# Query chunks in mixed tile order, two loads issued by ScalarE, and four queues written anew

## The chip, the cores and the metric

One Trainium2 chip; the kernel runs on 8 of its cores at once (two dies of four). The cores don't exchange anything: each has one batch entry. The metric is the device time of one launch in microseconds, which is that of the slowest core. Smaller is better.

## The reference

The block is a macaron layer over x of shape 8 x 256 x 256 (batch, sequence, width): half a feed-forward, attention, half a feed-forward, each with a layer norm ahead and a residual.

```python
x = x + 0.5 * ffn(layernorm(x), base_W, router_W, A, B, biases)
x = x + attn(layernorm(x), ...)
x = x + 0.5 * ffn(layernorm(x), base_W, router_W, A, B, biases)

def ffn(x, base_W, router_W, A, B, biases):          # 64 ranks, top 8, pairs share a logit
    logits = repeat(sigmoid(x @ router_W.T), 2) + biases
    gating = top8(logits) / sum(top8) * 8
    return x @ base_W.T + 2.0 * ((x @ A.T) * gating @ B.T)

def attn(x, ...):                                    # 16 heads, causal, S = 256
    q = rmsnorm(x @ w_qa.T, g_qa) @ w_qb.T           # 192 -> 16 x (128 + 64 rotary)
    ckv = x @ w_kva.T                                # 64 latent + 64 rotary, shared by the heads
    k, v = split(rmsnorm(ckv[:64], g_kva) @ w_kvb.T) # 16 x (128 + 128)
    scores = causal(([q, rope(q_pe)] @ [k, rope(k_pe)].T) * 192 ** -0.5)
    return (softmax(scores) @ v) @ w_o.T
```

## The kernel before

Each core has 256 rows, as two tiles of 128 (t = 0 and 1). Its work is cut into named stages, written `stage.t.i`, and a table ORDER (L61 to L110) has one list of words for each of TensorE, ScalarE, VectorE and GpSimd. Each engine goes through its list from first to last; where a stage needs another engine's result it waits on a semaphore, and everything behind it in the same list waits too. SyncE issues the 17 loads, one after the other (L290 to L306), and the two stores.

The first feed-forward (suffix f) runs norm, shift, turn_x (transposes to xT), route, gate (top 8), base, turn_h, lora, add. Attention follows on suffix q: norm, shift, turn_x_q (TensorE transposes, ScalarE copies to q_xT, L395), qkv (L799, four matmul passes of 320 columns), raw (VectorE multiplies by the gains gqs, L593), latents (transposes, ScalarE casts qlT, L407, VectorE makes its low part, L613), squares (ScalarE, L401, the sums for the norms), key_rotary (L604 to L607) and keys (L620, L623) for the shared key.

The weights of the queries are not used as they come. `absorb` multiplies the key weights into the non-rotary query weights (TensorE L827 in quarters of four heads, two parts each; ScalarE casts the high part, L418, VectorE makes the low part, L640, which raises `absorb_out`), and `rotary_w` splits the rotary weights into high and low parts (ScalarE L424, GpSimd L348). Both need loads: `qb_nope` (heads 0 to 3, 4 to 7, 8 to 15), `rotary_raw` (the same pieces) and `wk_raw`.

Then the queries come in chunks of four heads: chunk.t.c is quarter c of tile t, five matmuls of 512 columns into one PSUM bank (L861; it waits for `absorb_out` and `rotary_out` of its quarter). ScalarE evacuates the bank into qnat with the norm's factor (L437), VectorE and GpSimd apply the rotation (L659, L660; L355, L359), TensorE transposes the four heads (turn_q, L755) and ScalarE copies them out (L445). The bank that turn_q writes is also one of those that absorb uses. Before the change the chunk's number is n = 4 t + c: all of tile 0, then all of tile 1. The number sets which buffer is used and which count is waited for.

scores (L888), exps (L454), invert, scale_p, turn_p, values (L919) and project (L934, L937) are the attention proper; wvo (L842) multiplies value and output weights. The last feed-forward has suffix b. `fill` (L942) and `keep` (L947) are matmuls on a constant tile, whose result nobody reads.

Of the kernel before, what the change touches and what calls it, by code (L numbers as in the profile page):

```python
# [39 lines left out]

F32 = mybir.dt.float32
# [21 lines left out]
        fill.0.0 fill.0.1 fill.0.2 fill.0.3 fill.0.4 fill.0.5 fill.0.6 fill.0.7 fill.0.8 fill.0.9 fill.0.10  # L63
        turn_x_f.0.0 fill.0.11 turn_x_f.1.0 fill.0.12 route_f.0.0 fill.0.13 route_f.1.0 fill.0.14 base_f.0.0
        fill.0.15 base_f.1.0 turn_h_f.0.0 fill.0.16 fill.0.17 fill.0.18 lora_f.0.0 turn_h_f.1.0 absorb.0.0
        absorb.1.0 lora_f.1.0 fill.0.19 turn_x_q.0.0 gains.0.0 fill.0.20 fill.0.21 qkv.0.0 fill.0.22 fill.0.23
        fill.0.24 fill.0.25 latents.0.0 absorb.0.1 absorb.1.1 turn_x_q.1.0 chunk.0.0 qkv.1.0 chunk.0.1 keys.0.0
        absorb.0.2 absorb.1.2 absorb.0.3 absorb.1.3 turn_q.0.0 latents.1.0 chunk.0.2 scores.0.0 turn_q.0.1
        chunk.0.3 scores.0.1 turn_q.0.2 chunk.1.0 wvo.0.0 scores.0.2 turn_q.0.3 chunk.1.1 keys.1.0 turn_q.1.0
        scores.0.3 chunk.1.2 scores.1.0 turn_p.0.0 turn_q.1.1 chunk.1.3 turn_p.0.1 scores.1.1 values.0.0 wvo.0.1  # L70
        values.0.1 wvo.0.2 turn_p.0.2 scores.1.2 turn_q.1.2 turn_p.0.3 scores.1.3 wvo.0.3 values.0.2 values.0.3
        turn_p.1.0 turn_q.1.3 scores.1.4 scores.1.5 turn_p.1.1 project.0.0 turn_p.1.2 project.0.1 scores.1.6
# [6 lines left out]
        turn_x_f.0.0 turn_x_f.1.0 gate_f.0.0 gate_f.1.0 turn_h_f.0.0 turn_h_f.1.0 turn_x_q.0.0 gains.0.0
        rotary_w.0.0 absorb.0.0 squares.0.0 latents.0.0 rotary_w.0.1 absorb.0.1 turn_x_q.1.0 rotary_w.0.2  # L80
        chunk.0.0 rotary_w.0.3 keys.0.0 chunk.0.1 absorb.0.2 absorb.0.3 turn_q.0.0 chunk.0.2 latents.1.0
        turn_q.0.1 squares.1.0 chunk.0.3 exps.0.0 turn_q.0.2 chunk.1.0 exps.0.1 wvo.0.0 turn_q.0.3 chunk.1.1
        keys.1.0 turn_q.1.0 exps.0.2 chunk.1.2 turn_p.0.0 turn_q.1.1 exps.0.3 chunk.1.3 turn_p.0.1 exps.1.0
        wvo.0.1 turn_p.0.2 o.0.0 exps.1.1 turn_q.1.2 turn_p.0.3 wvo.0.2 wvo.0.3 exps.1.2 turn_q.1.3 turn_p.1.0
        exps.1.3 turn_p.1.1 o.0.1 turn_p.1.2 exps.1.4 exps.1.5 turn_p.1.3 exps.1.6 turn_x_b.0.0 turn_p.1.4
        turn_p.1.5 o.1.0 exps.1.7 turn_p.1.6 gate_b.0.0 o.1.1 turn_p.1.7 o.1.2 o.1.3 turn_x_b.1.0 turn_h_b.0.0
        gate_b.1.0 turn_h_b.1.0
    """,
    "vector": """
        norm_f.0.0 norm_f.1.0 norm_f.0.1 shift_f.0.0 norm_f.1.1 shift_f.1.0 gate_f.0.0 gate_f.0.1 gate_f.0.2  # L90
        gate_f.1.0 gate_f.0.3 gate_f.1.1 gate_f.0.4 gate_f.0.5 gate_f.1.2 gate_f.0.6 gate_f.1.3 gate_f.1.4
# [4 lines left out]
        scale_p.0.0 keys_low.1.0 turn_q.1.0 rotate.1.1 scores.0.3 scores.1.0 scale_p.0.1 invert.0.2 scale_p.0.2
        scores.1.1 rotate.1.2 turn_q.1.1 invert.0.3 invert.1.0 wvo.0.1 scale_p.0.3 scale_p.1.0 o.0.0 rotate.1.3
        scores.1.2 invert.1.1 turn_q.1.2 scores.1.3 scale_p.1.1 wvo.0.2 invert.1.2 wvo.0.3 scores.1.4 scores.1.5
        scale_p.1.2 o.0.1 invert.1.3 turn_q.1.3 scale_p.1.3 add_p.0.0 shift_b.0.0 invert.1.4 scores.1.6
        norm_b.0.0 invert.1.5 scale_p.1.4 invert.1.6 scale_p.1.5 scores.1.7 norm_b.0.1 scale_p.1.6 o.1.0  # L100
# [6 lines left out]
        rotate.0.1 rotary_w.0.3 rotate.0.2 rms.1.0 rotate.0.3 rotate.1.0 rotate.1.1 rotate.1.2 rotate.1.3
# [13 lines left out]
def build(nc, x, consts_in, gains_in, ffn_w, lora_b, qkv_w, wk, qb_nope_in, rotary_in, wv, wo_t_in, out):  # L121
    ctx = ExitStack()
    with ctx:
# [161 lines left out]
        @block.sync  # L285
        def _(sp):
            def load(dst, src, s):
                sp.dma_start(dst, src).then_inc(s, 16)  # L288
# [84 lines left out]
        def _(act):  # L373
# [134 lines left out]
        def _(dve):  # L508
# [242 lines left out]
        def _(pe):  # L751
# [120 lines left out]

            def scores(t, g):
# [180 lines left out]
```

## Time and profile before

| what | us |
|---|---|
| three runs | 81.21, 80.54, 81.03 (median 81.03) |
| the profiled execution | 81.19 |
| its span, first to last instruction, core 4 (slowest) | 79.4 |
| fastest core's span | 76.5 |
| TensorE busy (matmul) | 72.7, 92% |
| VectorE busy | 52.7, 66% |
| ScalarE busy | 46.5, 59% |
| GpSimd busy | 25.2, 32% |

The page divides the span of the slowest core among the engines. TensorE's share includes the dummy matmuls (10.0 us for L942), so it is not all work. DMA moves 7.56 MB in all, nearly all of it in the first 33 us. PE in the rows is the matmul, PEld the load of its weights, DVE VectorE, ACT ScalarE, POOL GpSimd, SPq SyncE's queue of issues. Line numbers are those of the kernel before.

### The profile page before, as it was taken

Reading aid. Unit: us, or ns where it says so; the run is one execution under the profiler, and the core shown is the slowest. Engines: PE = TensorE matmul, PEld = TensorE weight load, DVE = VectorE, ACT = ScalarE, POOL = GpSimd, SP = SyncE. Lnnn points to the kernel's source line nnn. Section 1 sums busy time; section 2 is a strip of 40 time slices with the busy share of each in tenths; the row PEclk is TensorE's granted clock in tenths of the full one; section 3 lists DMA queues with packets and bytes.
Section 4 is the critical chain, followed back from the end, with each engine's and each line's share of the span. In section 5 each row is a group of like instructions: output and inputs, shape, how many; then the busy total and the mean of one; then the engine's idle time right before and its main releaser. Section 6 shows DMA issues by size and latency. Waiting matters only on the chain.

```text
span 79.4 us, 1909 instructions; the slowest of 8 cores (76.5 to 79.4 us)
## 1 busy us (share of the span) xinstructions
PE 72.7 (92%) x640; PEld 62.2 (78%) x640; DVE 52.7 (66%) x234; ACT 46.5 (59%) x140; POOL 25.2 (32%) x49
## 2 busy tenths in 40 slices
PE   4999999998946999999999999999999999999940
PEld 4999877877633989959998869799999999887610
DVE  0160987526364266968899589999987868871930
ACT  6105111367285457999798977989696595404010
POOL 2054001559566366886343070300000060004000
PEclk9999999999999999999999999999999999999995
DMA  0769999699999741000000000000000000000011
GB/s 9 175 124 215 220 231 258 125 328 393 388 317 301 293 202 56 0 4 0 0 0 8 0 4 0 0 0 4 8 0 0 0 8 0 0 0 0 0 66 66
DMA packets 3321, 7.56 MB, mean 95 GB/s; under 512 B 560, under 2 KB 1904, under 8 KB 3184
## 3 DMA queue, kind: packets, MB, share of 16 engines
q1 hardware_dynamic: 3312, 7.44, 32.2%
q8 instruction: 5, 0.08, 0.4%
q14 instruction: 4, 0.03, 0.1%
HBM read 7.18 MB, written 0.26 MB: 94 GB/s over the span
## 4 chain that ended last, share of the span: by engine, by line
PE 61%; DMA 18%; SPq 12%; DVE 3%; issue 1%; ACT 1%
DMA qb_nope<-in_qb_nope 18%; PE bank L755 14%; PE bank L888 12%; SPq L288 12%; PE bank L861 9%; PE bank L919 7%; PE bank L934 5%; PE bank L842 5%; PE bank L827 3%; PE bank L937 3%; PE bank L766 1%; PE bank L775 1%; PE bank L784 1%; PE bank L947 1%; DVE out_sb L586 1%
## 5 line engine op out<-in xcount | busy, mean ns | idle before, releaser
L454 ACT ACTIVATE qb_nope<-qb_nope,low 128x128 f32<-128x128 f32 (+1 forms) x32 | 14.3, 457 | 0.0
L671 DVE CUSTOM_DVE_ANT_0 qb_nope<-bank,consts 128x128 f32<-128x128 f32 (+1 forms) x32 | 9.7, 352 | 2.4 <-issue 1.6
L942 PE MATMUL bank<-warm_src 128*128 128x128 f32 x52 | 10.0, 343 | 1.1 <-POOL rms_eps L317 1.1
L942 PEld LDWEIGHTS bank<-warm_src 128*128 128x128 f32 x52 | 9.1, 250 | 1.7 <-POOL rms_eps L317 1.1
L463 ACT COPY probT<-bank 128x512 f32<-128x512 f32 x12 | 7.0, 586 | 4.4 <-PE bank L755 3.7
L359 POOL TENSOR_TENSOR qnat<-qr 128x256 f32<-128x256 f32 x8 | 5.9, 732 | 11.1 <-DVE qr L660 11.0
L686 DVE TENSOR_TENSOR qb_nope<-qb_nope,inv 128x512 f32<-128x512 f32 x12 | 8.3, 696 | 0.1
L861 PE MATMUL bank<-wq_hi,qlT 128*128 128x512 f32 x16 | 7.0, 436 | 1.1 <-ACT qnat L437 1.1
L755 PE MATMUL bank<-consts,qb_nope 128*128 128x128 f32 x48 | 7.4, 276 | 0.0
L325 POOL TENSOR_SCALAR b_var<-b_mv 128x1 f32<-128x1 f32 x2 | 0.7, 362 | 19.1 <-DVE b_mv L546 19.1
L355 POOL TENSOR_TENSOR qr<-qnat,consts 128x256 f32<-128x256 f32 x8 | 6.0, 744 | 2.4 <-ACT qnat L437 2.3
L919 PE MATMUL bank<-probT,kc 128*64 128x128 f32 x96 | 6.5, 277 | 0.0
L454 ACT ACTIVATION_READ_ACCUMULATOR qb_nope<-qb_nope,low 128x1 f32 x32 | 6.4, 199 | 0.0
L861 PE MATMUL bank<-wq_lo,qlT 128*128 128x512 f32 x16 | 6.3, 393 | 0.0
L437 ACT ACTIVATE qnat<-bank,rms 128x512 f32<-128x512 f32 x8 | 5.5, 687 | 1.3 <-PE bank L861 1.2
L755 PEld LDWEIGHTS bank<-consts,qb_nope 128*128 128x128 f32 x48 | 5.4, 141 | 0.9 <-issue 0.7
L919 PEld LDWEIGHTS bank<-probT,kc 128*64 128x64 f32 x96 | 5.3, 137 | 0.9 <-issue 0.3
L348 POOL TENSOR_TENSOR wq_lo<-rotary_raw,wq_hi 128x512 fp32r<-128x512 f32 x4 | 5.1, 1278 | 2.5 <-ACT wq_hi L424 2.4
L827 PE MATMUL bank<-wk_raw,qb_nope 128*64 128x64 f32 x128 | 4.4, 224 | 1.1 <-DMA qb_nope<-in_qb_nope 1.1
L827 PEld LDWEIGHTS bank<-wk_raw,qb_nope 128*64 128x64 f32 x128 | 4.0, 138 | 1.8 <-DMA qb_nope<-in_qb_nope 1.7
L640 DVE TENSOR_TENSOR wq_lo<-bank,wq_hi 128x512 fp32r<-128x512 f32 x4 | 2.8, 688 | 3.7 <-ACT wq_hi L418 3.7
L888 PE MATMUL bank<-keyT_hi,qT_hi 128*128 128x256 f32 x16 | 4.9, 308 | 0.0
(146 smaller groups left out, 179.1 us busy)
## 6 DMA issues: line engine op xcount, KB each, us to landing
wo_t<-in_wo_t SPq DMA_DIRECT2D x1, 2048.0 KB, 17.9
qb_nope<-in_qb_nope SPq DMA_DIRECT2D x2, 384.0 KB, 9.5
qb_nope<-in_qb_nope SPq DMA_DIRECT2D x1, 768.0 KB, 14.6
wk_raw<-in_wk SPq DMA_DIRECT2D x1, 512.0 KB, 5.9
rotary_raw<-in_rotary SPq DMA_DIRECT2D x2, 256.0 KB, 11.1
rotary_raw<-in_rotary SPq DMA_DIRECT2D x1, 512.0 KB, 13.5
wv_raw<-in_wv SPq DMA_DIRECT2D x1, 512.0 KB, 17.8
qkv_wt<-in_qkv_w SPq DMA_DIRECT2D x1, 320.0 KB, 8.7
```

Of the source, the lines that this page charges most:

```text
L288: sp.dma_start(dst, src).then_inc(s, 16)
L355: nc.gpsimd.tensor_tensor(qr1[:, n % 2], qnat[:, n % QBUF, :, KL:KD], cos_t[:, t, :].unsqueeze(1).broadcast_to([P, HG, DR]), ALU.mult).the ...
L454: last = nc.scalar.activation(prob[:, n % BUF, part], neg[:, n % BUF, part], ACT.Exp, scale=-1.0, bias=low[:, t, h:h + 1], accum_out=den[: ...
L463: nc.scalar.copy(probT[:, n % BUF, :], probT_ps[:]).then_inc(probT_ready, 1)
L671: last = nc.vector.tensor_tensor_reduce(neg[:, n % BUF, part], score_ps[n % 2][:, part], mask[:, S - width:S], 1.0, BIG, ALU.add, ALU.min, ...
L686: nc.vector.tensor_tensor(by_head, by_head, inv[:, t, heads].unsqueeze(2).broadcast_to([P, GROUP[t], width]), ALU.mult).then_inc(prob_read ...
L755: return nc.tensor.transpose(dst, src, ident)
L827: last = mm(bank[two * QT:(two + 1) * QT, at:at + KL], qb_nope[:, h, rows], wk_raw[:, h, :], start=True, stop=True)
L861: last = mm(chunk_ps[:], q, w[:, part, heads, :].rearrange("p h c -> p (h c)"), start=(k == 0), stop=(k == len(parts) - 1))
L888: last = mm(score_ps[n % 2][:, j * width:(j + 1) * width], q[:, h, :], key[:, 0:width], start=(k == 0), stop=(k == len(parts) - 1))
L919: last = mm(o_ps[t][part][two * KL:(two + 1) * KL, pair * P:(pair + 1) * P], kc[:, k, 0:KL], probT[:, n % BUF, j * width + k * P:j * width ...
L942: mm(score_ps[1][:, 0:P], warm_src[:], warm_src[:], start=True, stop=True)
```

## The change

A list SEQ gives the chunks a new order: quarter 0 of both tiles first, then the rest of tile 0, then the rest of tile 1. On all engines the chunk's number is its place in SEQ. The first turn_q, which had no wait for the bank it writes, now waits until absorb's second quarter has been read out (`absorb_out` at least 2).

```diff
+SEQ = [(0, 0), (1, 0), (0, 1), (0, 2), (0, 3), (1, 1), (1, 2), (1, 3)]
             def turn_q(t, c):
-                n = NCH * t + c
+                n = SEQ.index((t, c))
                 pe.wait_ge(rot_ready, n + 1)
                 if n:
                     pe.wait_ge(qT_ready, n)
+                else:
+
+                    pe.wait_ge(absorb_out, 2)
...
-                pe.wait_ge(qT_ready, NCH * t + heads[-1] // HG + 1)
+                pe.wait_ge(qT_ready, SEQ.index((t, heads[-1] // HG)) + 1)
```

The loads of the gains and of the lora weights go from SyncE to ScalarE, behind its first activation, and SyncE's other loads come in a new order:

```diff
             load(fw[:, :, 0:RA], ffn_w[:, :, 0:RA], route_w_loaded)
-            load(gains[:], gains_in, gains_loaded)
-            load(lora_t[:], lora_b, lora_loaded)
             load(fw[:, :, RA:FW], ffn_w[:, :, RA:FW], base_w_loaded)
+            load(qb_nope[:, 0:4], qb_nope_in[:, 0:4], qb_nope_loaded[0])
+            load(rotary_raw[:, :, 0:4], rotary_in[:, :, 0:4], rotary_loaded[0])
             load(wk_raw[:], wk, wk_loaded)
-            load(qb_nope[:, 0:4], qb_nope_in[:, 0:4], qb_nope_loaded[0])
             load(qkv_wt[:], qkv_w, qkv_w_loaded)
-            load(rotary_raw[:, :, 0:4], rotary_in[:, :, 0:4], rotary_loaded[0])
+            load(rotary_raw[:, :, 4:8], rotary_in[:, :, 4:8], rotary_loaded[1])
             load(qb_nope[:, 4:8], qb_nope_in[:, 4:8], qb_nope_loaded[1])
-            load(rotary_raw[:, :, 4:8], rotary_in[:, :, 4:8], rotary_loaded[1])
-            load(rotary_raw[:, :, 8:16], rotary_in[:, :, 8:16], rotary_loaded[2])
             load(consts[:, C_MASK:C_ALL], consts_in[:, C_MASK:C_ALL], tables_loaded)
             load(qb_nope[:, 8:16], qb_nope_in[:, 8:16], qb_nope_loaded[2])
+            load(rotary_raw[:, :, 8:16], rotary_in[:, :, 8:16], rotary_loaded[2])
+            load(wv_raw[:], wv, wv_loaded)
             load(wo_t[:], wo_t_in, wo_loaded)
-            load(wv_raw[:], wv, wv_loaded)
...
             nc.scalar.activation(table_warm[:], nhalf[:], ACT.Exp)
+            act.dma_start(gains[:], gains_in).then_inc(gains_loaded, 16)
+            act.dma_start(lora_t[:], lora_b).then_inc(lora_loaded, 16)
```

All four lists of ORDER are new. Fills go from 26 to 11 (nine ahead of the first transpose where there were eleven, one between the two first transposes, one ahead of the second q transpose), keeps from six to two. TensorE's list begins so in the change (its first third, up to the chunks):

```diff
+        fill.0.19 fill.0.14 fill.0.6 fill.0.23 fill.0.13 fill.0.3 fill.0.8 fill.0.22 fill.0.11 turn_x_f.0.0
+        fill.0.4 turn_x_f.1.0 route_f.0.0 route_f.1.0 base_f.1.0 base_f.0.0 turn_h_f.0.0 lora_f.0.0 turn_h_f.1.0
+        gains.0.0 lora_f.1.0 absorb.0.0 turn_x_q.0.0 absorb.1.0 fill.0.21 turn_x_q.1.0 qkv.0.0 qkv.1.0
+        latents.0.0 absorb.0.1 latents.1.0 chunk.0.0 absorb.1.1 chunk.1.0 absorb.0.2 turn_q.0.0 chunk.0.1
+        absorb.1.2 absorb.0.3 absorb.1.3 keys.0.0 turn_q.1.0 chunk.0.2 keys.1.0 scores.0.0 turn_q.0.1 chunk.0.3
```

Two places matter most. The first is ScalarE behind the first feed-forward's f_hT copies, before the change; wq_hi from rotary_raw is rotary_w, wq_hi from bank is absorb, and gqs are the gains for raw:

```order
L388 ACTIVATE f_hT<-bank 64x128 x2
L395 COPY q_xT<-bank 128x2x128
L376 COPY gqs<-bank 128x256
L424 CAST wq_hi<-rotary_raw 128x2x4x64
L418 CAST wq_hi<-bank 128x2x4x64
L401 ACTIVATE out_sb,ms<-bank 128x192
L402 ACTIVATE out_sb,ms<-bank 128x64
L407 CAST qlT<-bank 128x2x128
L424 CAST wq_hi<-rotary_raw 128x2x4x64
L418 CAST wq_hi<-bank 128x2x4x64
L395 COPY q_xT<-bank 128x2x128
```

The same stretch of ScalarE in the change (its lines are two lower):

```order
L386 ACTIVATE f_hT<-bank 64x128
L422 CAST wq_hi<-rotary_raw 128x2x4x64
L386 ACTIVATE f_hT<-bank 64x128
L393 COPY q_xT<-bank 128x2x128
L422 CAST wq_hi<-rotary_raw 128x2x4x64
L393 COPY q_xT<-bank 128x2x128
L374 COPY gqs<-bank 128x256
L416 CAST wq_hi<-bank 128x2x4x64
L405 CAST qlT<-bank 128x2x128
```

The two casts of rotary weights moved up, the second now ahead of tile 1's q_xT and of gqs; and tile 1's q_xT came forward from behind absorb's second quarter.

The second place is VectorE around the chunks' first rotation. Before the change (key_rotary, keys, raw of tile 1, rotation, absorb, rotation):

```order
L604 SCALAR_TENSOR_TENSOR kr<-bank,q_rstd,consts 128x64
L605 SCALAR_TENSOR_TENSOR kr<-bank,q_rstd,consts 128x32
L607 SCALAR_TENSOR_TENSOR kr<-bank,q_rstd,consts 128x32
L620 TENSOR_TENSOR kc<-kr 128x64
L623 SCALAR_TENSOR_TENSOR kc<-bank,rms,gains 128x64
L593 TENSOR_TENSOR raw<-bank,gqs 128x128
L594 TENSOR_TENSOR raw<-bank,gqs 128x128
L659 TENSOR_TENSOR qr<-qnat,consts 128x4x32
L660 TENSOR_TENSOR qr<-qnat,consts 128x4x32
L640 TENSOR_TENSOR wq_lo<-bank,wq_hi 128x2x4x64
L659 TENSOR_TENSOR qr<-qnat,consts 128x4x32
L660 TENSOR_TENSOR qr<-qnat,consts 128x4x32
```

In the change, from the low parts of tile 1's latents to the low part of absorb's second quarter:

```order
L613 TENSOR_TENSOR qlT_lo<-bank,qlT 128x128
L616 TENSOR_TENSOR qlT<-bank,qlT 64x128
L604 SCALAR_TENSOR_TENSOR kr<-bank,q_rstd,consts 128x64
L605 SCALAR_TENSOR_TENSOR kr<-bank,q_rstd,consts 128x32
L607 SCALAR_TENSOR_TENSOR kr<-bank,q_rstd,consts 128x32
L620 TENSOR_TENSOR kc<-kr 128x64
L623 SCALAR_TENSOR_TENSOR kc<-bank,rms,gains 128x64
L604 SCALAR_TENSOR_TENSOR kr<-bank,q_rstd,consts 128x64
L605 SCALAR_TENSOR_TENSOR kr<-bank,q_rstd,consts 128x32
L607 SCALAR_TENSOR_TENSOR kr<-bank,q_rstd,consts 128x32
```

Behind these ten come the first rotation (two), keys of tile 1 (two) and absorb's low part of the second quarter: the work of tile 1 that used to lie behind the chunks of tile 0 now stands between its latents and absorb's second quarter.

## Rows read from the trace of the kernel before

**Rows 1.** The cores: span, mean granted clock of TensorE.

```profile
core 5: 76.5 us, clock 1.000
```

**Rows 2.** The chain of waits, core 4, in order of time: start us, us, what.

```profile
10.76 14.59 DMA qb_nope<-in_qb_nope
...
25.40 2.09 PE bank L827 x64
...
30.38 0.44 PE bank L755 x4
30.82 1.16 PE bank L861 x5
```

**Rows 3.** Stretches, core 4: us, busy PE, PEld, DVE, ACT, POOL, PEclk, DMA share, GB/s.

```profile
3.00:6.00 3.00, 3.00 (x16) 3.00 (x16) 1.66 (x8) 0.00 (x0) 1.06 (x4) 1.00 0.64 114
22.00:24.00 2.00, 0.90 (x4) 0.79 (x5) 1.48 (x6) 1.46 (x3) 1.55 (x2) 1.00 1.01 307
25.40:72.80 47.40, 47.40 (x458) 41.90 (x458) 37.19 (x164) 36.12 (x113) 14.91 (x24) 1.00 0.07 27
```

**Rows 4.** The timeline, TensorE of core 4: start us, us, instruction [idle before, releaser].

```profile
1.05 5.06 PE L942 MATMUL bank<-warm_src 128*128 128x128 f32 x22 [1.05 <-POOL rms_eps L317]
...
18.21 1.15 PE L827 MATMUL bank<-wk_raw,qb_nope 128*64 128x64 f32 x32 [0.35 <-DMA qb_nope<-in_qb_nope]
...
28.04 0.48 PE L861 MATMUL bank<-wq_hi,qlT 128*128 128x512 f32 x1
```

**Rows 5.** The timeline, TensorE of core 5.

```profile
15.20 1.24 PE L799 MATMUL bank<-qkv_wt,q_xT 128*128 128x320 f32 x4
...
25.12 0.48 PE L861 MATMUL bank<-wq_hi,qlT 128*128 128x512 f32 x1
```

**Rows 6.** The page, DMA issues: what, count, KB each, us to landing.

```profile
qb_nope<-in_qb_nope SPq DMA_DIRECT2D x2, 384.0 KB, 9.5
...
rotary_raw<-in_rotary SPq DMA_DIRECT2D x2, 256.0 KB, 11.1
```

**Rows 7.** The timeline, ScalarE of core 4.

```profile
16.62 0.62 ACT L424 CAST wq_hi<-rotary_raw 128x512 fp32r<-128x512 f32 x1 [1.00 <-DMA rotary_raw<-in_rotary]
...
17.63 0.33 ACT L401 ACTIVATE out_sb<-bank 128x192 f32<-128x192 f32 x1
...
18.14 0.38 ACT L407 CAST qlT<-bank 128x256 fp32r<-128x256 f32 x1
18.93 0.62 ACT L424 CAST wq_hi<-rotary_raw 128x512 fp32r<-128x512 f32 x1 [0.41 <-DMA rotary_raw<-in_rotary]
...
19.93 0.38 ACT L395 COPY q_xT<-bank 128x256 f32<-128x256 f32 x1
```

**Rows 8.** The timeline, SyncE of core 4 (issues).

```profile
2.31 0.59 SPq L288 DMA_DIRECT2D gains<-in_gains  x1
...
3.49 0.60 SPq L288 DMA_DIRECT2D fw<-in_ffn_w  x1
```

**Rows 9.** The timeline, VectorE of core 4.

```profile
28.42 0.68 DVE L640 TENSOR_TENSOR wq_lo<-bank,wq_hi 128x512 fp32r<-128x512 f32 x1
...
31.68 0.28 DVE L613 TENSOR_TENSOR qlT_lo<-bank,qlT 128x128 fp32r<-128x128 f32 x1
...
32.30 0.28 DVE L604 SCALAR_TENSOR_TENSOR kr<-bank,q_rstd,consts 128x64 f32<-128x64 f32 x1
...
32.82 0.28 DVE L659 TENSOR_TENSOR qr<-qnat,consts 128x128 f32<-128x128 f32 x1
...
34.07 0.38 DVE L620 TENSOR_TENSOR kc<-kr 128x64 f32<-128x64 f32 x1
34.37 0.27 DVE L623 SCALAR_TENSOR_TENSOR kc<-bank,rms,gains 128x64 f32<-128x64 f32 x1
```

**Rows 10.** The timeline around the tail of core 4, ScalarE and TensorE.

```profile
71.61 0.37 ACT L395 COPY b_xT<-bank 128x256 f32<-128x256 f32 x1 [2.22 <-PE bank L755]
...
72.12 0.66 PE L766 MATMUL bank<-fw,b_xT 128*128 128x96 f32 x4
```

More of the change, by code:

```diff
@@ L62 @@
     "tensor": """
[L63 to L72, printed above, removed]
@@ new lines @@
+        scores.1.0 chunk.1.3 scores.1.1 turn_q.1.2 turn_p.0.1 wvo.0.1 values.0.0 values.0.1 wvo.0.2 turn_p.0.2
+        scores.1.2 scores.1.3 turn_p.0.3 wvo.0.3 values.0.2 values.0.3 turn_p.1.0 turn_q.1.3 scores.1.4
+        project.0.0 scores.1.5 turn_p.1.1 project.0.1 turn_p.1.2 values.1.0 scores.1.6 turn_p.1.3 turn_x_b.0.0
+        scores.1.7 turn_p.1.4 values.1.1 values.1.2 values.1.3 turn_p.1.5 route_b.0.0 values.1.4 turn_p.1.6
+        project.1.0 turn_p.1.7 values.1.5 values.1.6 values.1.7 project.1.1 project.1.2 project.1.3 base_b.0.0
@@ L77 @@
+        keep.0.4 turn_x_b.1.0 route_b.1.0 base_b.1.0 turn_h_b.0.0 lora_b.0.0 keep.0.2 turn_h_b.1.0 lora_b.1.0
     """,
     "scalar": """
[L79 to L87, printed above, removed]
+        turn_x_f.0.0 turn_x_f.1.0 gate_f.0.0 gate_f.1.0 turn_h_f.0.0 rotary_w.0.0 turn_h_f.1.0 turn_x_q.0.0
@@ new lines @@
+        rotary_w.0.1 turn_x_q.1.0 gains.0.0 absorb.0.0 latents.0.0 squares.0.0 squares.1.0 latents.1.0 chunk.0.0
+        absorb.0.1 chunk.1.0 rotary_w.0.2 rotary_w.0.3 chunk.0.1 absorb.0.2 turn_q.0.0 absorb.0.3 keys.0.0
+        turn_q.1.0 chunk.0.2 keys.1.0 turn_q.0.1 chunk.0.3 exps.0.0 turn_q.0.2 chunk.1.1 turn_q.0.3 wvo.0.0
+        exps.0.1 chunk.1.2 exps.0.2 turn_q.1.1 turn_p.0.0 exps.0.3 chunk.1.3 turn_p.0.1 exps.1.0 o.0.0 wvo.0.1
+        turn_p.0.2 turn_q.1.2 wvo.0.2 turn_p.0.3 exps.1.1 wvo.0.3 o.0.1 turn_p.1.0 exps.1.2 exps.1.3 turn_q.1.3
@@ L92 @@
+        gate_f.1.0 gate_f.0.3 gate_f.1.1 gate_f.0.4 gate_f.1.2 gate_f.0.5 gate_f.0.6 gate_f.1.3 gate_f.1.4
         gate_f.1.5 gate_f.1.6 gains.0.0 add_f.0.0 norm_q.0.0 norm_q.0.1 shift_q.0.0 add_f.1.0 norm_q.1.0
-        norm_q.1.1 raw.0.0 absorb.0.0 shift_q.1.0 latents.0.0 absorb.0.1 key_rotary.0.0 keys.0.0 raw.1.0
-        rotate.0.0 absorb.0.2 rotate.0.1 keys_low.0.0 absorb.0.3 scores.0.0 rotate.0.2 latents.1.0
-        key_rotary.1.0 rotate.0.3 scores.0.1 keys.1.0 rotate.1.0 scores.0.2 wvo.0.0 invert.0.0 invert.0.1
@@ L96 @@
[L96 to L100, printed above, removed]
@@ L101 @@
-        invert.1.7 scale_p.1.7 o.1.1 gate_b.0.0 gate_b.0.1 gate_b.0.2 gate_b.0.3 gate_b.0.4 gate_b.0.5
-        gate_b.0.6 o.1.2 o.1.3 add_p.1.0 shift_b.1.0 norm_b.1.0 norm_b.1.1 gate_b.1.0 gate_b.1.1 gate_b.1.2
-        gate_b.1.3 gate_b.1.4 gate_b.1.5 gate_b.1.6 add_b.0.0 add_b.1.0
+        norm_q.1.1 shift_q.1.0 raw.0.0 absorb.0.0 raw.1.0 latents.0.0 latents.1.0 key_rotary.0.0 keys.0.0
+        key_rotary.1.0 rotate.0.0 keys.1.0 absorb.0.1 rotate.1.0 absorb.0.2 rotate.0.1 absorb.0.3 turn_q.1.0
@@ L107 @@
[L107 removed]
+        norm_f.0.0 norm_f.1.0 norm_q.0.0 norm_q.1.0 rotary_w.0.0 rotary_w.0.1 rms.0.0 rms.1.0 rotate.0.0
+        rotate.1.0 rotary_w.0.2 rotate.0.1 rotary_w.0.3 rotate.0.2 rotate.0.3 rotate.1.1 rotate.1.2 rotate.1.3
         norm_b.0.0 norm_b.1.0
```

31 lines of the change are left out of this document (19 added, 12 removed).

## Prediction

> **What bounds the kernel now.** I looked at the cores first. The time is that of the slowest core, core 4, and its neighbours in the list are not equal: core 5 does the same work in 76.5 us [rows 1], 2.9 us less than core 4's 79.4. All cores have one program, so the 2.9 us are something that reaches core 4 late. The chain of waits names it: a DMA, the load of qb_nope for heads 8 to 15, issued at 10.76 and landed at 25.35, and then matmul after matmul [rows 2]. The table by stretches says the same: from 25.40 to 72.80 TensorE is busy for 47.40 of 47.40 us [rows 3]. So this kernel has three parts: up to about 28 us it waits for loads, then TensorE is the bound for 45 us, then a short chain of gate, route and store. A change can gain in three ways only: start the gapless part sooner, have less TensorE work in it, or shorten the tail.
>
> Where the gapless part starts I read at one matmul, the first of chunk.0.2 (L861 behind the transposes of raw): 28.04 on core 4 [rows 4], 25.12 on core 5 [rows 5]. The difference, 2.92 us, is the whole difference of the spans. What is done after that matmul takes as long on both.
>
> Before it, core 4 waits three times for a load: ScalarE's cast of the first rotary weights (16.62, 1.00 idle), TensorE's absorb of quarter 1 (18.21), ScalarE's cast of rotary weights 4 to 7 (18.93) [rows 4, 7]. The loads are a queue of bytes: what lands when follows from how many bytes were asked for ahead.
>
> **The change, step by step.** T0 below is the start of chunk.0.2. The profiled execution took 81.19 us (span 79.4 and 1.8 around it); the median of the runs shown is 81.03, so 0.16 less. The sum is made against 81.19.
>
> *Work that leaves the gapless part.* In the change chunk.1.0 and turn_q.1.0 are done ahead of chunk.0.2: 1.16 (five matmuls of 512 columns) and 0.44 (four transposes) [rows 2], together 1.60 us that come out from behind T0. Latents.1 and keys.1 move forward too, but the first stands directly ahead of T0 in both orders and the second costs 0.1; I take nothing for them. So the new kernel breaks even where its T0 is 28.04 + 1.60 = 29.64.
>
> *The load that now decides.* ScalarE does its list in order. In the change the cast of rotary weights 4 to 7 stands ahead of tile 1's xT copy and of the gains copy (its rows are shown with the change), so all of tile 1's qkv, and the weights that absorb needs, wait for that load; call its landing R1. The change asks for it behind the same set of loads that now stands up to the first rotary weights, plus itself, 256 KB. Now the next 384 KB behind that set are qb_nope 4 to 7 [rows 6]; the set is complete at 16.6 [rows 7] and those 384 KB at 18.2 [rows 4], so 256 KB of them at 16.6 + 1.6 x 256/384 = 17.7. That is R1 if nothing starts sooner.
>
> *Earlier issue.* Gains and lora leave SyncE, and every later issue moves up: the base weights from 3.49 to 2.31 [rows 8]. Is the DMA hungry then? In 3 to 6 us its share is 0.64 [rows 3], so 36% of 3 us, 1.08 us, are idle. The gain g lies between 0 and 1.08. The hole is exactly where the issues move forward, and the two small loads still go through the same engines, so I take 0.8, an estimate: R1 = 16.9.
>
> The Trainium skill, "DMA: Bandwidth & Descriptors", section "Issuing engines are not separate DMA queues", speaks against this step: transfers from any issuing engine run on the same 16 DMA engines, and a second issuer saves only the time on the sequencer, usually small. By it g would be near 0 (81.1 us, the second rival below); the idle share in 3 to 6 us speaks for some gain, and no row here shows a second issuer.
>
> *From R1 to T0.* ScalarE: the cast 0.62 and the xT copy 0.38 [rows 7]; TensorE qkv.1 1.24 [rows 5]; VectorE's two multiplies for raw 0.28 each [rows 9]: R1 + 2.8. ScalarE meanwhile casts latents 0 (0.38), squares both tiles (0.51 each, from 17.63 to 18.14 now) and then casts latents 1 (0.38) [rows 7]; it starts at R1 + 2.4 and ends at R1 + 4.15. Then VectorE has a queue that it did not have: latents low and key_rotary.0, 1.14 (31.68 to 32.82 now), keys.0 0.57 (0.30 + 0.27), key_rotary.1 0.52, rotate.0.0 0.40 (two of 0.28, overlapped as the three from 32.30 to 32.82), keys.1 0.57, absorb low 0.68 [rows 9], together 3.90: R1 + 8.05. The last one is what the new wait of turn_q.0.0 (absorb_out at least 2) asks for. Behind that wait on TensorE stand chunk.0.1, three absorbs, keys.0 and turn_q.1.0; ScalarE's evacuation of chunk.0.1 and the rotations wait for them. I count about 0.8 us of TensorE's time lost there. Then TensorE runs turn_q.0.0 0.44, chunk.0.1 1.16, three absorbs at 2.09/4 = 0.52, turn_q.1.0 0.44 [rows 2] and some 0.3 for keys and gaps, 3.9: T0 = R1 + 12.0 = 28.9. Against 29.64 that is 0.74 gained.
>
> *Loads after R1.* They come in another order, but the amount up to and including heads 8 to 15 of both weights is the amount that is now in at 25.35 [rows 2]; 0.8 sooner is 24.6. ScalarE comes to that cast at R1 + 7.6 = 24.5 and has nothing to evacuate before 26.5, so it hides.
>
> *Fills.* 15 of 26 dummy matmul pairs go. They lie before T0, where TensorE waits for loads on core 4: 0 there. Two of those that leave stand ahead of the first transpose; four passes of 0.23 (22 in 5.06 [rows 4]) are 0.9 us where TensorE's own fills are what is late, as on core 5 (first rival).
>
> *Tail.* Four of six keeps go. route_b.1.0 now starts at 72.12, its xT copy was ready at 71.61 + 0.37 = 71.98 [rows 10]: 0.1 gained at most where a keep stood between.
>
> Sum: 81.19 - 0.74 - 0.1 = 80.35, so **80.3 us**, 0.9% under the median.
>
> **The rivals.**
>
> *The loads stop lagging on every core.* Core 4's loads lag behind core 5's, and that is worth 2.9 us; if the new sequence takes the lag away, all cores go like core 5. There qkv starts at 15.20 and T0 is 25.12 [rows 5]; with 0.9 us of fills gone qkv starts at 14.3, and qkv.1 directly behind it at 15.4, as if R1 were 14.4. T0 = 26.4, against 25.12 + 1.60 = 26.7: 0.3 gained on core 5, 76.5 - 0.3 - 0.1 + 1.8 = 77.9 us. For it: core 5 runs the same program with the same bytes. Against it: nothing in the change reduces the bytes that the cores ask for at one time.
>
> *The earlier issue buys nothing.* g = 0, R1 = 17.7, T0 = 29.7: even with now, less 0.1 in the tail, 81.1 us.
>
> *Slower: the rotary load lands no sooner than now.* If the DMA queue is held up where it is today, R1 stays at 18.9 [rows 7], and T0 = 30.9, 1.25 past break-even: 82.3 us. It decides from R1 = 17.6 upward. For it: the cast that now waits is ahead of tile 1's whole chain, so a late load costs in full. Against it: 384 KB of qb_nope no longer lie ahead of it.
>
> *The clock falls back without the fills.* At the start, 22 passes of 128 columns took 5.06 us [rows 4], 0.23 each, against 0.11 for a transpose of 128 columns in the gapless part [rows 2], so TensorE begins at 1.2 GHz and comes to 2.4 GHz while it is busy. With fewer fills it may fall to 1.2 GHz between 8 and 23 us. The qkv matmuls would take twice their 1.24, and that is on the way to T0: about +1.1, 81.4 us. Against it: from 22 to 24 us TensorE is busy for 0.90 of 2.00 and the granted clock is 1.00, 2.4 GHz [rows 3].
>
> **How the numbers follow.** A measurement of this kernel can tell about 1% from no change (80.22 and 81.84 are the bounds). Chances: the forecast 0.42 (its own range 79.8 to 80.8, from g = 1.08 and 0.3), no lag 0.18 (77.9 to 79.8, by how many cores lose it), no gain by issue 0.15 (80.8 to 81.4), rotary late 0.13 (81.6 to 82.6), clock 0.12 (80.9 to 82.3). Faster by over 1%: 0.18 and about half of the forecast's range, 0.20, is 0.38. Slower by over 1%: 0.13 and half of the clock's with a little beside, 0.07, is 0.20. The rest, 0.42, is within 1%. The range leaves out the fastest part of the first rival and the slowest of the third and fourth: 78.0 to 82.2.
>
> **What would show it.** In the profile after: base weights issued at about 2.3 on SyncE and the DMA share in 3 to 6 us above 0.64; the cast of rotary weights 4 to 7 on core 4 at about 16.9; a wait of TensorE of about 0.8 ahead of the first turn_q, ended by VectorE's absorb low; chunk.0.2 at about 28.9, and no gap behind it. If the rotary cast starts after 17.6, if transposes ahead of T0 take 0.23 in place of 0.11, or if TensorE has gaps behind T0, the forecast is wrong, and the place says by which rival. If the spans of all cores close up near 76.5, it is the first one.

## The result and the profile after

The change made the kernel slower: 83.13 us median against 80.80 (four runs of each), a ratio of 1.0307 (95% interval 1.0248 to 1.0366). The prediction was 80.3 us, in a range of 78.0 to 82.2. Ratios here leave disturbed executions out, so they are not the quotients of the medians. Timed again on another chip, where the kernel before took 82.78, the change took 83.05, a ratio of 1.0084 (1.0004 to 1.0165): slower again, by less.

The cores of the profiled execution (83.17 us) first, those that the text uses; columns as in [rows 1].

```profile
core 0: 76.6 us, clock 1.000
core 3: 79.2 us, clock 0.978
core 6: 81.4 us, clock 0.942
```

The early cores did not move: core 0 takes 76.6 us with either kernel. The latest two are later, 81.4 and 80.9 us where the kernel before has 79.4 and 79.1, and these two (core 6 with 0.942, core 2 with 0.941) have a granted clock well under the others; core 3 has 0.978. The page says where, in the row of the clock over the 40 slices of core 6:

```profile
PEclk9999999555999999999999999999999999999985
```

Three slices from 14.2 to 20.4 us are at half speed, 1.2 GHz. The stretches of 2 us show what TensorE did before; core 6 (columns as in [rows 3]):

```profile
10.00:12.00 2.00, 1.28 (x5) 0.68 (x6) 1.90 (x12) 0.51 (x2) 0.00 (x0) 1.00 0.97 224
12.00:14.00 2.00, 1.21 (x4) 0.43 (x4) 1.74 (x7) 0.55 (x2) 0.93 (x3) 0.97 0.97 236
14.00:16.00 2.00, 1.89 (x22) 1.47 (x24) 0.88 (x4) 0.11 (x1) 1.38 (x5) 0.50 1.08 324
18.00:20.00 2.00, 2.00 (x6) 1.22 (x5) 0.00 (x0) 1.14 (x3) 0.24 (x1) 0.50 1.06 405
```

It was busy for 1.28 and 1.21 of 2 us, waiting the rest, and then the clock fell, just as the work came. On core 0 the second of these stretches is full, and its clock stays at 1.00:

```profile
12.00:14.00 2.00, 2.00 (x37) 1.37 (x36) 1.83 (x8) 0.51 (x2) 1.30 (x4) 1.00 1.08 330
```

Waiting alone does not settle it. Core 4 was busy for still less of that stretch, and its clock is 1.00 in this stretch and in all others from 6 to 28 us:

```profile
12.00:14.00 2.00, 1.03 (x15) 0.68 (x16) 1.18 (x6) 0.62 (x2) 1.05 (x3) 1.00 0.87 176
```

So the clock falls behind such waits on some cores and not on others; which ones, no run here tells.

What the late cores wait for is in the chain of waits of core 6, in order of time (columns as in [rows 2]):

```profile
4.20 9.77 DMA wk_raw<-in_wk
...
14.11 1.12 PE bank L827 x16
...
18.06 3.53 PE bank L799 x8
...
26.61 0.61 DVE wq_lo L640
...
27.36 0.63 PE bank L755 x4
```

The load of wk is issued at 4.20 and lands at 13.97; in the kernel before it landed between 9.6 and 11.3 on all cores. From 14.11 the first absorb, q's transposes and qkv run without a break, at half clock. The last two rows are the wait that the prediction expected: VectorE's low part of absorb, then the first turn_q; but TensorE is idle there for only 0.15 us, not 0.8. The timeline of TensorE gives the size, core 6 and then core 0 (columns as in [rows 4]):

```profile
14.11 1.12 PE L827 MATMUL bank<-wk_raw,qb_nope 128*64 128x64 f32 x16 [0.75 <-DMA wk_raw<-in_wk]
...
17.85 3.74 PE L799 MATMUL bank<-qkv_wt,q_xT 128*128 128x320 f32 x8
...
31.41 0.48 PE L861 MATMUL bank<-wq_hi,qlT 128*128 128x512 f32 x1
```

```profile
12.40 0.69 PE L827 MATMUL bank<-wk_raw,qb_nope 128*64 128x64 f32 x16
...
14.54 2.32 PE L799 MATMUL bank<-qkv_wt,q_xT 128*128 128x320 f32 x8
...
26.68 0.48 PE L861 MATMUL bank<-wq_hi,qlT 128*128 128x512 f32 x1
```

The qkv of both tiles takes 3.74 us in place of 2.32. Chunk.0.2 starts at 31.41 on core 6 and at 26.68 on core 0, 4.73 us apart, and the spans are 4.8 apart. Of the 4.73, 1.71 lie ahead of the first absorb (14.11 against 12.40) and 3.02 behind it, where core 6 has the lower clock. Behind chunk.0.2 all cores again take the same time, as before.

On core 2 a second wait stands in ScalarE's timeline:

```profile
9.95 0.27 ACT L386 ACTIVATE f_hT<-bank 64x128 f32<-64x128 f32 x1 [1.87 <-PE bank L755]
12.01 0.62 ACT L422 CAST wq_hi<-rotary_raw 128x512 fp32r<-128x512 f32 x1 [1.79 <-DMA rotary_raw<-in_rotary]
12.54 0.27 ACT L386 ACTIVATE f_hT<-bank 64x128 f32<-64x128 f32 x1
```

The cast of the first rotary weights waits 1.79 us for its load, and f_hT of tile 1, the input of lora of tile 1, stands behind it.

### The profile page after: what moved, and what is told of

Same layout as the page of the kernel before. It is cut to its first block, busy times and chain, and to the rows that moved or that the text cites. A ratio compares the mean times of both kernels' runs of the same rounds, so it can differ in the third digit from the quotient of the medians.

```text
span 81.4 us, 1835 instructions; the slowest of 8 cores (76.6 to 81.4 us)
## 1 busy us (share of the span) xinstructions
PE 73.5 (90%) x602; PEld 60.0 (74%) x602; DVE 53.0 (65%) x234; ACT 46.7 (57%) x140; POOL 25.4 (31%) x49
## 4 chain that ended last, share of the span: by engine, by line
PE 71%; DMA 12%; DVE 4%; SPq 4%; ACT 3%; issue 2%; DVEq 0%
PE bank L755 16%; DMA wk_raw<-in_wk 12%; PE bank L891 12%; PE bank L861 9%; PE bank L922 7%; PE bank L937 5%; PE bank L842 5%; PE bank L827 5%; PE bank L799 4%; SPq L288 4%; PE bank L940 2%; PE bank L775 2%; PE bank L784 2%; PE bank L766 1%; PE bank L945 1%
## 5 line engine op out<-in xcount | busy, mean ns | idle before, releaser
L452 ACT ACTIVATE qb_nope<-qb_nope,low 128x128 f32<-128x128 f32 (+1 forms) x32 | 14.2, 453 | 0.0
L827 PEld LDWEIGHTS bank<-wk_raw,qb_nope 128*64 128x64 f32 x128 | 5.0, 159 | 2.7 <-issue 2.7
L827 PE MATMUL bank<-wk_raw,qb_nope 128*64 128x64 f32 x128 | 5.9, 250 | 0.8 <-DMA wk_raw<-in_wk 0.8
L945 PE MATMUL bank<-warm_src 128*128 128x128 f32 x22 | 5.6, 436 | 1.1 <-POOL rms_eps L315 1.1
L945 PEld LDWEIGHTS bank<-warm_src 128*128 128x128 f32 x22 | 5.0, 330 | 1.2 <-POOL rms_eps L315 1.1
L755 PE MATMUL bank<-consts,qnat 128*128 128x128 f32 x32 | 5.0, 278 | 0.2
```

The source lines that it names most:

```text
L452: last = nc.scalar.activation(prob[:, n % BUF, part], neg[:, n % BUF, part], ACT.Exp, scale=-1.0, bias=low[:, t, h:h + 1], accum_out=den[: ...
L755: return nc.tensor.transpose(dst, src, ident)
L827: last = mm(bank[two * QT:(two + 1) * QT, at:at + KL], qb_nope[:, h, rows], wk_raw[:, h, :], start=True, stop=True)
L945: mm(score_ps[1][:, 0:P], warm_src[:], warm_src[:], start=True, stop=True)
```

## The experiments

Three causes were open: the waits that the new order of loads and ScalarE's early cast make (1), the clock that falls in them (2), and the fills that are gone (3). Each ratio is against the kernel before, timed on the same chip; there were three chips, one with 82.09 to 82.61 for the kernel before, one with 82.78, one with 81.06. The change itself was run twice more, on the first two and not on the third:

> The changed kernel itself, for times on the chip of the next three. Theory 1 (clock): in the slowest core TensorE runs at 1.2 GHz in some stretch between 6 and 21 us, and the time is 82.9 to 83.6 us.

> The changed kernel, timed beside the next three on one chip in five rounds: 83.0 to 83.6 where before is 82.1 to 82.6, so 1 to 2% slower, as on the chip before; and some core at 1.2 GHz in a stretch ahead of chunk.0.2.

The first gave 83.09 against 82.15, without an interval, the second the 1.0084 told above. So the experiments have a loss of about 1% to explain, and the 3.1% did not come again. In both profiles some cores have qkv at 1.2 GHz (3.67 on core 2, 3.75 on core 1, in place of 2.32).

| run | median us | before | ratio (95% interval) |
|---|---|---|---|
| after_fills: 15 fills back | 82.23 | 82.09 | 1.012 (0.992 to 1.032) |
| after_fills_cast: and casts later | 81.77 | 82.09 | 1.0023 (0.997 to 1.008) |
| after_cast: casts later | 83.61 | 82.09 | 1.030 (0.998 to 1.062) |
| after_6fills: 6 fills ahead of the waits | 82.02 | 82.15 | 0.9995 (0.9935 to 1.0055) |
| after_6fills_cast: and casts later | 82.38 | 82.15 | 1.0036 (0.9995 to 1.0077) |
| after_6fills_cast_wk: and wk first | 82.01 | 82.15 | 0.994 (0.988 to 1.000) |
| after_6front: 6 fills at the start | 83.36 | 82.61 | none |
| after_6fills_sp: SyncE issues again | 84.75 | 82.61 | 1.044 (1.032 to 1.056) |
| after_6fills_absorb: absorb sooner | 82.78 | 82.61 | 1.0047 (0.9986 to 1.0108) |
| before_loads: old queues, new loads | 84.92 | 82.61 | 1.041 (1.032 to 1.050) |
| before_thin: old kernel, 15 fills less | 82.38 | 82.09 | 1.012 (0.987 to 1.036) |
| before_thin_x5: the same, more runs | 83.22 | 82.78 | 1.0045 (0.993 to 1.016) |
| after_cast_wk: wk first, casts later | 81.44 | 82.78 | 0.990 (0.980 to 0.999) |
| before_act: only the issue by ScalarE | 80.96 | 82.78 | 0.985 (0.976 to 0.994) |
| after_wk: only wk first | 84.79 | 81.06 | 1.039 (1.033 to 1.045) |
| after_cast2: only casts later | 83.05 | 81.06 | 1.010 (1.003 to 1.016) |

**Fills back.** All 15, at the places that they had (after_fills), also with the casts behind the gains copy (after_fills_cast), and the casts alone (after_cast):

```diff
-        gains.0.0 lora_f.1.0 absorb.0.0 turn_x_q.0.0 absorb.1.0 fill.0.21 turn_x_q.1.0 qkv.0.0 qkv.1.0
+        gains.0.0 fill.0.19 fill.0.20 lora_f.1.0 fill.0.21 absorb.0.0 turn_x_q.0.0 absorb.1.0 fill.0.22 turn_x_q.1.0
+        fill.0.23 fill.0.24 fill.0.25 qkv.0.0 qkv.1.0
```

> The changed kernel with 26 fills again, at the places they had between the same stages. Theory 1 (clock): in the changed kernel the two slowest cores run from about 13 to 21 us at 1.2 GHz because TensorE had too little to do before; with the fills no core does, and the slowest core is as late as the slowest full-clock core of the changed kernel, 79.2 us span, so 80.5 to 81.2 us. Theory 2 (the waits for loads alone make the time): the fills fill waits and change nothing, 82.8 to 83.4. Theory 3 (the new chunk order itself costs): also about 83.

> Both: 26 fills and the casts moved. If the two costs add, this is the fastest of the three, 79.8 to 80.6 us; if the clock alone made the loss, it equals the run with fills alone.

> The changed kernel, ScalarE's two casts of rotary weights moved behind both f_hT copies, both q_xT copies and the gains copy, all else as changed. Theory 2 (ScalarE's list holds f_hT of tile 1 until the first rotary weights land): TensorE's idle 0.8 to 1.1 us ahead of lora of tile 1 goes; the clock may then hold, 80.5 to 81.5 us. Theory 1 (clock by lack of fills): TensorE still waits for wk at about 13 to 14 us and falls to 1.2 GHz there, so 82.3 to 83.1.

In the profiles of the two runs with fills all eight cores have a clock of 1.00 in every stretch from 6 to 28 us. But chunk.0.2 comes at 28.5 to 29.9 on every core, also where the loads are early (26.7 on core 0 without them): 15 fills are TensorE's own work, and on the early cores they are the path. The median came down to that of before; the interval is wide. The casts alone show no gain (1.030, in a wide interval too).

**Six fills, and their place.** Two ahead of each lora and two ahead of the first absorb (after_6fills), or all six ahead of the first transpose (after_6front):

```diff
-        ... turn_h_f.0.0 lora_f.0.0 turn_h_f.1.0 gains.0.0 lora_f.1.0 absorb.0.0
+        ... turn_h_f.0.0 fill.0.0 fill.0.1 lora_f.0.0 turn_h_f.1.0 gains.0.0 fill.0.2 fill.0.5 lora_f.1.0 fill.0.7 fill.0.9 absorb.0.0
```

> The changed kernel with six more fills, only where TensorE waits on the late cores: two ahead of lora of tile 0, two ahead of lora of tile 1, two ahead of the first absorb. With the 15 put back everywhere all cores came to chunk.0.2 at 28.5 to 29.9, also those whose loads were early, so part of those fills had gone onto the path. Theory 1: the clock holds on most cores and the late cores come to chunk.0.2 at 28.0 to 29.2: 80.3 to 81.4 us. If fills can't help because the wait ended by ScalarE comes anyway: 83.

> The changed kernel with the same number of six more fills, but all ahead of the first transpose, where TensorE has nothing else to do. Theory 1 (it is the idle time between 10 and 14 us that lets the clock fall, not the number of fills): some cores run qkv at 1.2 GHz as in the changed kernel, 82.8 to 83.5 us. Rival (more dummy work of any place helps): as with the six ahead of the waits, about 82.0.

The first came down to the time of the kernel before (0.9995), not below it as expected. The times of the second have no interval, but two cores make a pair. TensorE's timeline, core 1 of after_6fills:

```profile
15.22 0.69 PE L827 MATMUL bank<-wk_raw,qb_nope 128*64 128x64 f32 x16 [0.18 <-DMA wk_raw<-in_wk]
...
17.37 2.32 PE L799 MATMUL bank<-qkv_wt,q_xT 128*128 128x320 f32 x8
...
29.51 0.48 PE L861 MATMUL bank<-wq_hi,qlT 128*128 128x512 f32 x1
```

Core 1 of after_6front:

```profile
15.07 1.12 PE L827 MATMUL bank<-wk_raw,qb_nope 128*64 128x64 f32 x16 [0.73 <-DMA wk_raw<-in_wk]
...
18.81 3.79 PE L799 MATMUL bank<-qkv_wt,q_xT 128*128 128x320 f32 x8
```

Both wait for wk until about 15.1. The stretches from 12 to 16 us tell them apart, first after_6fills, then after_6front:

```profile
12.00:14.00 2.00, 1.75 (x10) 1.30 (x9) 1.72 (x7) 0.79 (x2) 0.35 (x1) 1.00 0.89 261
14.00:16.00 2.00, 1.82 (x23) 1.26 (x22) 1.44 (x5) 0.00 (x0) 1.01 (x3) 1.00 0.95 278
```

```profile
12.00:14.00 2.00, 1.66 (x7) 0.91 (x7) 1.17 (x5) 0.79 (x2) 0.03 (x1) 1.00 0.98 257
14.00:16.00 2.00, 1.27 (x18) 0.96 (x16) 1.71 (x6) 0.00 (x0) 1.37 (x4) 0.74 0.79 225
```

With the fills in the wait the clock holds and qkv starts 2.15 us after the first absorb and takes 2.32; without, 3.74 and 3.79. The clock is worth (3.74 + 3.79) - (2.15 + 2.32) = 3.06 us to such a core. In number the fills are the same, so in this pair the place made the difference. In the profile of after_6fills all eight cores keep 1.00 from 6 to 28 us. Over all profiles such fills make a fall rarer and do not rule it out: between 6 and 32 us the clock fell on 13 of 24 cores in the three profiles of the change, on 7 of 40 in the five kernels with these six fills, and on none of 16 with all 15 back.

**The loads and the casts.** The new loads in the old kernel, then each edit alone in the changed one, then both:

```diff
+            load(wk_raw[:], wk, wk_loaded)
             load(qb_nope[:, 0:4], qb_nope_in[:, 0:4], qb_nope_loaded[0])
             load(rotary_raw[:, :, 0:4], rotary_in[:, :, 0:4], rotary_loaded[0])
-            load(wk_raw[:], wk, wk_loaded)
...
-        gate_f.1.0 turn_h_f.0.0 rotary_w.0.0 turn_h_f.1.0 turn_x_q.0.0
-        rotary_w.0.1 turn_x_q.1.0 gains.0.0 absorb.0.0
+        gate_f.1.0 turn_h_f.0.0 turn_h_f.1.0 rotary_w.0.0 turn_x_q.0.0
+        turn_x_q.1.0 rotary_w.0.1 gains.0.0 absorb.0.0
```

> The kernel before with its own queues and all its fills, and only the loads of the change (gains and lora by ScalarE, SyncE's new order). Loads theory: heads 8 to 15 land sooner and the late cores come to chunk.0.2 earlier, but wk lands 3 us later and holds absorb and, behind it, lora of tile 1: between 1% faster and 1% slower than before. If the new order of loads makes the loss by itself: 82.9 and more where before is 82.1.

> The changed kernel with only wk loaded ahead of the first query and rotary weights. With both edits (wk ahead, casts moved) the time was 1% under before. If wk is the whole cause: 81.4 where before is 82.8. If both are needed: the first rotary weights now land at 13.5 to 15, and ScalarE holds f_hT of tile 1 for them, so lora and absorb wait longer than in the change: 83 to 84.

> The changed kernel with only ScalarE's casts moved: the first of rotary weights behind f_hT of tile 1, the second behind q_xT of tile 1. If the cast is the whole cause: 81.4 where before is 82.8. If both are needed: absorb, ahead of q's transposes on TensorE, waits for wk at 13 to 15 and the clock falls there: 82.8 to 83.6.

> The changed kernel without any fill put back: only wk loaded ahead of the first query and rotary weights, and ScalarE's first cast of rotary weights behind f_hT of tile 1, the second behind q_xT of tile 1. If the late loads and the waits for them opened the idle stretch in which the clock falls, it holds now on most cores: 81.6 to 82.4, as with six fills. If it is the fills that were taken out, whatever the loads do, the clock falls as before: 83.0 to 83.6.

The old kernel with the new loads is 4.1% slower, with all its fills. TensorE of its core 4 (chunk.0.2 is at 32.12 there):

```profile
15.82 1.15 PE L827 MATMUL bank<-wk_raw,qb_nope 128*64 128x64 f32 x32 [2.82 <-DMA wk_raw<-in_wk]
...
20.77 2.34 PE L799 MATMUL bank<-qkv_wt,q_xT 128*128 128x320 f32 x4
```

It waits 2.82 us for wk, and then one tile's qkv takes 2.34 in place of 1.24 [rows 5]. Five of its cores wait 2.2 to 2.8 us for wk, and the clock of all five falls behind that wait, though all fills are in their old places; on the two that do not wait for wk it holds. With wk alone moved ahead, the first rotary weights land later and ScalarE's cast holds tile 1 for longer; ScalarE and TensorE of core 6 of after_wk:

```profile
15.14 0.62 ACT L422 CAST wq_hi<-rotary_raw 128x512 fp32r<-128x512 f32 x1 [3.90 <-DMA rotary_raw<-in_rotary]
```

```profile
16.08 1.19 PE L784 MATMUL bank<-lora_t,f_hT 64*128 64x256 f32 x2 [3.36 <-ACT f_hT L386]
```

With the casts alone moved, wk is the wait; core 6 of after_cast2:

```profile
13.72 0.69 PE L827 MATMUL bank<-wk_raw,qb_nope 128*64 128x64 f32 x16 [1.33 <-DMA wk_raw<-in_wk]
...
16.89 2.84 PE L799 MATMUL bank<-qkv_wt,q_xT 128*128 128x320 f32 x8
```

With wk alone moved the loss is there in full (1.039). With the casts alone 1% is left (1.010); the change itself was not timed on that chip, so whether they took back a part is not known. Both together take the loss away, with not one fill put back: 0.990, on the chip where the change has 1.0084. TensorE of the slowest core, core 3 of after_cast_wk:

```profile
13.14 0.98 PE L827 MATMUL bank<-wk_raw,qb_nope 128*64 128x64 f32 x16
...
16.74 2.34 PE L799 MATMUL bank<-qkv_wt,q_xT 128*128 128x320 f32 x8
```

No wait for wk stands ahead of the first absorb. The clock did fall on this core ahead of qkv (0.98 and later 1.12 for an absorb that takes 0.69), but without the waits it comes to chunk.0.2 at 29.46, 1.95 us before core 6 of the change. So the loss needs both, the waits and no fills in them: it goes when the waits go (after_cast_wk), and it goes when fills in the waits hold the clock (after_6fills). The new order of the chunks is in both kernels, so it does not make the loss by itself. How much of the loss is the clock is estimated in the next section.

With six fills in, the same two edits show less:

> The same with ScalarE's first cast of rotary weights moved behind f_hT of tile 1 and the second behind q_xT of tile 1. Theory 2: lora of tile 1 no longer waits for the first rotary weights, worth up to 1 us on the cores where these land after 12: 79.8 to 81.0. If wk, which lands 1.3 us later, decides anyway: as the run without it.

> The same and wk loaded ahead of the first query and rotary weights, as in the kernel before. If wk is what the first absorb waits for, the late cores come to q's transposes about 1.5 us sooner: 79.0 to 80.3. If the first rotary weights then become the wait (they land 1.5 us later, and ScalarE's q_xT copies stand behind their cast): no faster than without.

1.0036 and 0.994: wk first is worth 1% there, the casts alone nothing. Six fills are not a warrant either: in after_6fills_cast one core (core 6, clock 0.944) lost the clock, in after_6fills_cast_wk one too (core 6, 0.961), and each was the slowest of its run.

**Fills out of the old kernel.**

> The kernel before with 15 of its 26 fills taken out (the eleven kept stand where the change has them: nine ahead of the first transpose, one behind it, one ahead of q's transpose), nothing else. Theory 1: the clock falls on some cores before 22 us and the time rises to 81.8 to 83. Theory 2 or 3: no core loses the clock, 80.6 to 81.0, or 0.3 less by shorter queues.

> The kernel before with 15 of its fills taken out, in five rounds, for an interval. Fills theory: the clock falls on some core in most executions, 0.5 to 1.5 us slower than before. Loads theory: with the old order of loads TensorE has work when it needs it, and the time is that of before within 0.5%.

1.012 (0.987 to 1.036) and 1.0045 (0.993 to 1.016): neither shows a loss, and neither rules out one of 1.5%. But the clock falls here too. In the profile of before_thin it fell on four cores of eight between 8 and 22 us, and the slowest, core 2 with 80.3 us, is one of them; in that of before_thin_x5 on one, not the slowest. TensorE of core 2 of before_thin:

```profile
13.22 1.74 PE L827 MATMUL bank<-wk_raw,qb_nope 128*64 128x64 f32 x32 [1.29 <-DMA qb_nope<-in_qb_nope]
...
17.91 2.38 PE L799 MATMUL bank<-qkv_wt,q_xT 128*128 128x320 f32 x4
```

One tile's qkv takes 2.38 in place of 1.24 [rows 5], behind a wait for the first query weights. So without these fills the old order of loads has waits, too, in which the clock can fall. That taking them out costs time by itself is not shown, and not ruled out.

**The issue by ScalarE.** The two loads back on SyncE, in the kernel with six fills; and in the old kernel only these two loads moved:

```diff
-            load(gains[:], gains_in, gains_loaded)
-            load(lora_t[:], lora_b, lora_loaded)
...
+            act.dma_start(gains[:], gains_in).then_inc(gains_loaded, 16)
+            act.dma_start(lora_t[:], lora_b).then_inc(lora_loaded, 16)
```

> The kernel with six fills ahead of the waits, and the loads of gains and lora issued by SyncE again, ahead of the base weights, as before. The prediction's term of 0.8 us for the earlier issue: all later loads land 0.8 later on the late cores, 82.6 to 83.0 against 82.0. The rival that issue by ScalarE buys nothing: the landings stay within the spread of the cores and the time within 0.5% of the run without this edit.

> The kernel before, its own queues, fills and order of loads; only gains and lora are issued by ScalarE in place of SyncE. The prediction's term: every later load is asked for 1.2 us sooner and lands 0 to 1.08 us sooner, 0.8 taken: 0.5 to 1.0 us faster than before. If issue by another engine buys nothing: within 0.3 us of before. With six fills in the changed kernel the way back (SyncE issues them) cost 2.7 us.

The second has the lowest ratio of all and beats both kernels: 0.985 (0.976 to 0.994), a gain of 1.2 us by the interval's middle, 0.5 to 2.0 by its ends. On the same chip before_thin_x5 has the loads of before (and 15 fills less). The slowest core of each, TensorE's wait for qb_nope 8 to 15, first before_thin_x5 (core 4), then before_act (core 3):

```profile
27.04 2.08 PE L827 MATMUL bank<-wk_raw,qb_nope 128*64 128x64 f32 x64 [2.17 <-DMA qb_nope<-in_qb_nope]
```

```profile
24.74 2.08 PE L827 MATMUL bank<-wk_raw,qb_nope 128*64 128x64 f32 x64 [0.93 <-DMA qb_nope<-in_qb_nope]
```

Over the eight cores that load lands at 24.35 and at 23.13 in the mean, 1.2 us apart, as much as SyncE's issue of the base weights moved [rows 8]. That is one execution against one, and the kernel before itself, in its profile on another chip, has a mean of 23.13 as well. So the gain in time is measured, and that it came by this load is argued, not shown. The way back (after_6fills_sp, 1.044) agrees in sign; its size is more than the landings explain, as wk lands only 0.5 us later in the mean. The clock fell on three of its cores.

**The new wait of turn_q.** Absorb's second quarter moved ahead on three engines:

> The kernel with six fills ahead of the waits, and the second quarter of absorb done sooner: TensorE's second part ahead of chunk.0.0, ScalarE's cast ahead of that chunk's evacuation, VectorE's low part directly behind latents of tile 1. In the profiled run of the change, the chain to chunk.0.2 went through VectorE's low part (ended at 27.2), for which the first turn_q waited; the rotation is ready at about 26.6. If that is so, qkv's start to chunk.0.2 takes 11.5 in place of 12.1 us, and the time is 0.6 under the run without this edit: about 81.4. If the rotation is what is late, 12.1 stays.

No gain. From qkv's start to chunk.0.2 core 2 takes 12.45 us (16.93 to 29.38) where after_6fills takes 12.1. The wait on VectorE is gone, but GpSimd's rotation ends at 25.25, and the first turn_q starts at 25.31: the rotation was as late as the absorb all along.

## Why the prediction was wrong

- **What bounds the kernel: held.** Loads up to chunk.0.2, then TensorE without a gap. Behind chunk.0.2 all cores still take one time.
- **Work out of the gapless part: 1.60 forecast, 1.44 measured.** On core 0, chunk.0.2 moved from 25.24 to 26.68 with the same span; the tail's 0.1 did not come. Mis-sized by 0.26 in all.
- **"The load that now decides": the step that failed.** It took the second rotary weights, R1 = 16.9, and this load did land at 15.9 to 16.9 on the late cores. But no core's chain of waits goes through it: those of cores 3, 4 and 6 go back to wk, those of 1 and 2 to the first rotary weights, those of 0, 5 and 7 to the first feed-forward's weights. I followed one moved cast and not the other. The first cast stands ahead of f_hT of tile 1, and wk had gone behind 640 KB of query and rotary weights, while TensorE's first absorb stands ahead of q's transposes. The rows of both were in the order and the diff. The sum has no term for them. With only one of the two put right a loss stays (after_cast2 1.010, after_wk 1.039), with both it is gone (after_cast_wk 0.990).
- **"Fills ... 0 there": failed with it.** Nothing is charged for a fill in a wait, but there it can hold the clock. The prediction had this as its last rival, at 0.12 and +1.1 us, for one tile's qkv. It is 3.06 us on a late core, as absorb, transposes and both tiles' qkv run at half clock. The argument against it was a row of the kernel before (22 to 24 us, 0.90 of 2.00 at full clock [rows 3]); on core 6 of the change the clock fell behind rows of 1.28 and 1.21, so that row was no assurance.
- **Earlier issue: 0.8 forecast, 1.2 measured** in before_act. That is over the upper bound of 1.08, but its interval (0.5 to 2.0) takes in both. The Trainium skill, "DMA: Bandwidth & Descriptors", section "Issuing engines are not separate DMA queues", calls the sequencer's time that is saved usually small against the DMA itself; measured here, in a row of 17 loads, it goes with 1.5% of the kernel.
- **From R1 to T0, 12.0: near, by luck.** Core 3's second cast starts at 16.90 and chunk.0.2 at 29.26, 12.4 later; but core 3's chain goes back to wk, whose landing let qkv start at about the time that R1 would have. The 0.8 us of TensorE at the first turn_q are 0.15 on cores 2 and 6, and the rotation there ends as late as the absorb that the wait was put down to.

An estimate of the loss without the clock: core 6 at full clock would have come to chunk.0.2 at 31.41 - 3.06 = 28.35, and core 2 about as early. The slowest would then be core 1 with 78.8 us or core 3 with 79.2 (core 3 itself ran at 1.2 GHz from about 8 to 11 us). With 1.8 us around the span that is 80.6 to 81.0, within 1% of the 81.19 of before. By this estimate all of the loss is the clock; without it the change would have gained 0.2 to 0.6 us, against 0.84 in the prediction's sum.

Open is why the loss is 3.1% on one chip and 0.8% on another. The kernel before is slower on the second (82.78 against 80.80), and the change is not; no run tells why. Open is also what the new order of the chunks is worth: the best kernel with it (0.990) has the earlier issue as well, which alone gave 0.985.

## What to carry to other kernels

When a load is moved back, look up on every engine who waits for it first, and what stands behind that wait in the same queue; one moved cast or one moved load can hold a tile's whole chain. A dummy matmul in a wait is not always free to remove: price it with the matmuls behind it at 1.2 GHz, and put the few that stay where TensorE waits, not at the start. Undo a bundle part by part: here one part alone (two small loads on another queue) was worth more than the whole.

## What the runs showed of the hardware that was not expected

The clock fell in the change without any long stop: on core 6 the waits between 10 and 14 us were 0.40, 0.45, 0.15 and 0.75 us. The Trainium skill, "TensorE: Matmul & The Clock Gate", section "Why this matters for your kernels", names an idle gap between bursts of matmuls as what loses speed in mid-kernel. The trace agrees that idle time comes ahead of the fall, and differs in that no single gap made it: there were several short ones, with matmuls between them. On core 4, with a like share of waiting, the clock held.

A place in SyncE's row of issues is worth time: with two loads of 129 KB together taken out of it, the kernel took 0.985 (0.976 to 0.994) of its time.
